# Moving one sample's softmax weights and value sums one expert earlier, and redealing the last additions among the engines

### What is the reference?

```python
x = L0_attn_x                                   # (8, 512, 128)
xn = _layernorm(x)
s = attention_over_heads(xn, Wq, Wdown, Wup, Wout)   # per token, 16 heads x 16 heads of 8: out @ Wout + bout
#   q = xn @ Wq + bq ; k, v = split((xn @ Wdown + bdown) @ Wup + bup) ; rope on q and k
#   att = softmax(einsum('bthd,btgd->bthg', q, k) / sqrt(8)) ; out = einsum('bthg,btgd->bthd', att, v)
# ffn: causal attention along the 8 samples, h1 = xn + proj, layer norm, router,
#      top 2 of 8 experts with capacity 1280, gelu MLP 128 -> 256 -> 128, weighted scatter back
g = silu(h1 + moe_out)
return x + s * g
```

### What was edited?

Sample 6's exponentials follow expert 4 instead of expert 5, and so do the value sums of sample 5. `attention_out(5)` moves from behind expert 7 to ahead of it. Behind expert 7 both halves of `sum_values(7)` now stand together ahead of `attention_out(3)` and `attention_out(6)`. Of the row sums at the end TensorE keeps one sample (3) of two, VectorE takes five (4, 5, 2, 6, 7) instead of four, GpSimd keeps two; the base and last rows are read, and the results stored, in new orders.

```diff
-EXPONENTIAL_AFTER = {1: 4, 3: 5, 5: 6, 6: 7}
+EXPONENTIAL_AFTER = {1: 4, 3: 5, 4: 6, 6: 7}
-SUMS_AFTER = {1: 3, 3: 4, 5: 5}
+SUMS_AFTER = {1: 3, 3: 4, 4: 5}
-OUT_AFTER = {6: (4,)}
+OUT_AFTER = {6: (4, 5)}
-PE_ROWS, POOL_ROWS, DVE_ROWS = {2: 0, 3: 6}, (0, 1), (4, 5, 6, 7)
-BASES_AHEAD = (3, 4)
-BASE_ORDER = (0, 4, 5, 1, 6, 7, 2, 3)
-READ_ORDER = (4, 0, 5, 6, 1, 7, 2, 3)
-SILU_ORDER = (4, 5, 0, 6, 1, 7, 2, 3)
-POOL_GATES, DVE_GATES = (0, 1), (4, 5, 6, 7, 2, 3)
-STORE_ORDER = (4, 5, 0, 6, 7, 1, 2, 3)
+PE_ROWS, POOL_ROWS, DVE_ROWS = {3: 0}, (0, 1), (4, 5, 2, 6, 7)
+BASES_AHEAD = (3, 5)
+BASE_ORDER = (4, 5, 2, 6, 7, 0, 3, 1)
+READ_ORDER = (4, 0, 5, 2, 1, 6, 7, 3)
+SILU_ORDER = (4, 5, 0, 2, 6, 1, 7, 3)
+POOL_GATES, DVE_GATES = (0, 1), (4, 5, 2, 6, 7, 3)
+STORE_ORDER = (4, 5, 2, 0, 6, 7, 1, 3)
...
-            q_read(S - 1)
-            attention_out(5)
             turn_rows(S - 2)
             pe.wait_ge(W["part_kept"], PARTS * E)
             attention_out(2)
+            turn_sums(S - 1)
+            for p in range(2):
+                sum_values(S - 1, p)
             attention_out(3)
-            turn_sums(S - 1)
-            sum_values(S - 1, 0)
             attention_out(S - 2)
-            sum_values(S - 1, 1)
-            tail_start(2)
-            tail_base(2)
+            tail_start(3)
             attention_out(S - 1)
-            tail_sum(2)
-            tail_start(3)
             tail_base(3)
             tail_sum(3)
```

### What does the profiler show before the change?

The page is one execution under the profiler, slowest core; times in us unless marked ns, Lnnn a source line. Parts: engine busy times, 40 slices in busy tenths (PEclk is TensorE's granted clock), DMA queues, the critical chain, the costliest instruction groups (busy, mean ns, idle before and its releaser), DMA issues.

```text
span 369.2 us, 5569 instructions
## 1 busy us (share of the span) xinstructions
PE 297.0 (80%) x1916; PEld 252.8 (68%) x1916; DVE 345.3 (94%) x492; ACT 177.3 (48%) x392; POOL 247.5 (67%) x279
## 2 busy tenths in 40 slices
PE   0656939484955498699997999999999999699983
PEld 0545829383954498598896967968878796467841
DVE  5968999999998979999999889999999999999895
ACT  3648573846282042512212277565757657364231
POOL 2099986685500577777777969777776777726892
PEclk9966567885895689989999999999999999689988
DMA  7499999000000011111111594242423421149386
GB/s 186 113 215 248 277 307 276 7 2 0 2 1 0 31 51 52 58 51 52 59 52 51 158 295 130 80 123 71 137 69 117 144 71 44 50 140 357 105 232 173
DMA packets 62090, 42.32 MB, mean 115 GB/s; under 512 B 5673, under 2 KB 58734, under 8 KB 62062
## 3 DMA queue, kind: packets, MB, share of 16 engines
q1 hardware_dynamic: 57454, 32.45, 33.1%
q0 software_dynamic: 4608, 9.51, 7.6%
HBM read 18.65 MB, written 23.30 MB: 114 GB/s over the span
## 4 chain that ended last, share of the span: by engine, by line
DVE 46%; PE 20%; POOL 15%; issue 8%; SPq 5%; DMA 3%; ACT 3%; DVEq 0%; ACTq 0%; POOLq 0%
DVE prod L343 10%; POOL prod L1417 7%; DVE prod L335 6%; PE banks L1024 5%; DVE score L676 5%; PE banks L1042 4%; DVE score L513 3%; POOL slot_rows L1451 3%; POOL qkv_h L335 2%; DVE score L663 2%; POOL last_rows L1489 2%; PE banks L897 2%; SPq L360 2%; DVE prod L332 2%; PE banks L876 2%
## 5 line engine op out<-in xcount | busy, mean ns | idle before, releaser
L1451 POOL DMA_INDIRECT slot_rows<-rows_all,scatter_at x64 | 61.7, 964 | 44.7 <-DVE scatter_at L650 25.5
L1489 POOL DMA_INDIRECT expert_rows<-flat,to_at x70 | 70.1, 1001 | 23.9 <-issue 17.2
L343 DVE TENSOR_TENSOR prod<-score,banks 128x2048 f32<-128x2048 f32 x28 | 61.9, 2266 | 0.0
L1042 PE MATMUL banks<-c_identf,prod 128*128 128x128 f32 x448 | 51.9, 278 | 2.2 <-DVE prod L343 2.2
L1417 POOL TENSOR_TENSOR prod<-rows_all,block_kv 128x64 f32<-128x64 f32 (+3 forms) x64 | 48.4, 791 | 7.7 <-DVE score L513 7.7
L1042 PEld LDWEIGHTS banks<-c_identf,prod 128*128 128x128 f32 x448 | 50.8, 144 | 2.5 <-DVE prod L343 2.5
L1001 PE MATMUL banks<-flat 128*128 128x512 f32 (+1 forms) x96 | 38.2, 541 | 4.7 <-ACT flat L1315 2.5
L1010 PE MATMUL banks<-flat 128*128 128x128 f32 x320 | 37.0, 275 | 0.0
L1010 PEld LDWEIGHTS banks<-flat 128*128 128x128 f32 x320 | 36.8, 192 | 0.3
L897 PE MATMUL banks<-wx,qkv_h 128*128 128x128 f32 x192 | 27.6, 301 | 8.3 <-DVE xn_all L554 3.9
L1001 PEld LDWEIGHTS banks<-flat 128*128 128x128 f32 x96 | 17.5, 193 | 24.1 <-issue 13.9
(11 more groups left out here) (215 smaller groups left out, 627.8 us busy)
## 6 DMA issues: line engine op xcount, KB each, us to landing
slot_rows<-prod SPq DMA_DIRECT2D x20, 264.0 KB, 6.4
flat<-slot_rows SPq DMA_DIRECT2D x16, 264.0 KB, 3.3
expert_rows<-prod SPq DMA_DIRECT2D x8, 512.0 KB, 5.9
xn_all<-in_x SPq DMA_DIRECT2D x4, 512.0 KB, 4.8
last_rows<-prod SPq DMA_DIRECT2D x4, 512.0 KB, 6.9
flat<-in_w SPq DMA_DIRECT2D x16, 128.0 KB, 2.2
prod<-expert_rows SPq DMA_DIRECT2D x4, 512.0 KB, 7.4
qkv_h<-expert_rows SPq DMA_DIRECT2D x4, 512.0 KB, 7.4
```

Source lines behind the costliest of these rows:

```text
L343: return eng.tensor_tensor(value_pair(a // 2)[:, a % 2, :].rearrange("p (g h d) -> p g h d", g=H, h=H), p.rearrange("p h g -> p g h").unsq ...
L1042: i = M.matmul(head_bank(s, p)[:, a * P:(a + 1) * P], value_pair(p)[:, a % 2, g * D:(g + 1) * D], C["identf"][:], is_transpose=True, start ...
L1451: Q.indirect_dma_start(slots_d, bass.IndirectOffsetOnAxis(ap=scatter_at[:, k, n:n + 1], axis=0), z2x[:, h, s, part], None, element_offset= ...
L1489: Q.indirect_dma_start(expert_d if e < E - 1 else last_d, bass.IndirectOffsetOnAxis(ap=to_at[:, e % 3, a:a + 1], axis=0), ye[:, e % 2, a, ...
```

### How fast was the old version?

| | before |
|---|---|
| median of 3 runs | 372.67 us (371.05 to 372.85) |
| profiled execution | 371.05 us, span 369.2 us |
| mean granted TensorE clock | 0.882 |
| VectorE busy | 345.3 us (94%) |
| TensorE busy | 297.0 us (80%) |
| GpSimd busy | 247.5 us (67%) |
| ScalarE busy | 177.3 us (48%) |

### What was predicted before the run?

The prediction took the kernel to be bound by the chain through expert 7, its scatter, last-row reads and VectorE's final work. Minus 1.5 us for an earlier end, plus 1 for the fifth sample, gave about 372.2 us, range 369.3 to 376.5.

### Faster or slower?

Change in run time: +1.4%.

| | before | changed |
|---|---|---|
| median | 371.86 us (369.9 to 372.85; the three runs of the table above and one more) | 377.1 us (375.87 to 379.04, 4 runs) |
| ratio | | 1.0144, 95% interval 1.0109 to 1.0178 |
| profiled execution | 371.05 us, span 369.2 us | 377.62 us, span 375.8 us |
| granted clock | 0.882 | 0.887 |
| VectorE, TensorE busy | 345.3, 297.0 us | 344.3, 289.7 us |

A forecast was written before the change was run, and what follows sets the result against it.

The forecast's parts named there:

- What ends last: End of kernel: waits run through expert 7's start, copies and scatter (first row group 334.22), then last-row reads and VectorE's final work.
- The moved sums wait 1.9 us and end at 294.5: TensorE behind expert 4: sums wait for sample 5's products; expert 5 starts 9 us later, expert 6 about 2 us later.
- The idle of 2.80 us at 317 shrinks: TensorE, sample 5's division: below 1 us idle, some 5 us slowed work returns, attention_out(5) adds 2.1; expert 7 1.5 us sooner.
- GpSimd's scatters of experts 5 to 7 run back to back: GpSimd from 305: about 12.7 us each plus 2, ending near 345 instead of 346.6.
- Sum: minus 1.5, plus 1: Whole kernel: VectorE's end begins 1 to 1.5 us sooner, its fifth sample adds; about 372.2 us, no real change.
- The strongest way to slower: New 1.9 us idle drops clock to 0.50; sums 9 to 11 us, base reads hit last scatter; 376 us; slower 0.31.
- VectorE's fifth sample: plus 1: VectorE's end: 1.4 us base, 0.8 last rows (1.7 if GpSimd slows it), partly replacing waits for TensorE's two samples.

### Why was the prediction wrong?

The prediction was 372.2 us (369.3 to 376.5), no real change, with faster and unchanged given about the same chance; the measured time is 377.1 us, 1.4% slower, just outside the range and on the side given 0.31.

The main cause: the changed kernel reads back the rows of the first seven experts 10 us later (337.5 instead of 327.3 us), so that these 4.2 MB of reads share the DMA engines with the last expert's scatter. The time from that scatter's last issue to its landing grew from 1.3 to 4.6 us, and the additions of the last expert's rows, and with them the end, wait for it. Shown in both directions: the kernel before, with nothing but a wait that holds these reads until 337.6 us, took 374.77 us, 3.4 us more than before (ratio 1.0091, 1.0053 to 1.0129), with a landing of 4.7 us; the changed kernel with half the bytes in those reads took 374.25 us, about 2.8 us less than the change, with a landing of 1.3 us. The rest of the loss comes from the new deal and orders of the samples: that part alone took 373.81 us, 2.2 us more than before.

Point by point:

- *What ends last: expert 7, its scatter, the last-row reads, VectorE's final work.* Right up to the last-row reads. Behind them the end hangs on GpSimd and not on VectorE: in all eight kernels profiled the span ended 8.1 to 8.2 us after GpSimd's last addition began. From before to after, that addition moved by 6.6 us, as the span did, and VectorE's last one by 4.8.
- *The moved sums wait 1.9 us and end at 294.5; expert 5 starts there.* Nearly: they waited 2.21 us, took 8.87 us instead of 7.15, and expert 5 started at 295.58. Expert 6 came 4.2 us later than before (306.86 against 302.71), where about 2 were expected.
- *The idle of 2.80 us at 317 shrinks and its slow clock goes, so expert 7 is ready some 1.5 us sooner.* The idle and the slow projection went (1.06 us for it instead of 2.08), but the granted clock fell later, to 0.50 at 322 to 324 us. Expert 7's first scatter left 0.56 us later than before, its last one 1.06 us later.
- *GpSimd's scatters of experts 5 to 7 run back to back, from 305 to near 345.* The mechanism was right: its idle moved from 8.22 us ahead of expert 7 to 9.36 us ahead of expert 5. The times were 306.4 and 347.7.
- *Sum: minus 1.5, plus 1.* This is the step that failed. The minus 1.5 let the last-row reads follow the last scatter's end as closely as before; in place of 1.5 us less there were 1.06 us more for the scatter's issue and 3.3 us more for its landing. The same row of scatters that keeps GpSimd busy ends the issue of expert 6's at 334.0 instead of 326.0 us, and with it moves the base reads. The collision was named, but only as a part of the slower case, hanging on the clock; it needs no slow clock. With the new places of the sums, exponentials and attention_out(5) alone, and the end as before, the sums took 7.21 us at full clock, and the program took 375.45 us (ratio 1.0099, 1.0082 to 1.0117).
- *The strongest way to slower, by the clock falling behind the new idle.* The clock did fall in the changed kernel, and the time came near the 376 us of this case, but by another way. With that idle filled by 20 transposes the clock stayed up, the sums took 7.15 us, and the program still took 377.37 us. The sums ended no earlier for it (295.7 us in both), so what the fallen clock costs by itself stays open. The landing of 4.7 us and a loss of 3.4 us came with the added wait alone, where no sums were moved.
- *VectorE's fifth sample: plus 1.* The term was too small, and it missed the path. The end of the change alone cost 2.2 us (ratio 1.006, 1.0038 to 1.0083). In its profile VectorE ended only 0.5 us later (366.18 against 365.68). But ScalarE's silus stand behind VectorE's additions, in order, and GpSimd's last products behind the silus: GpSimd waited 2.5 and 2.1 us for them, and its last addition began 2.3 us later, as much as the span grew. This is read from the trace; no run changed the silu order alone. The order of TensorE's last sums is not the reason: that order alone took 372.53 us, ratio 1.0013 (0.9981 to 1.0044).

The two halves, 3.7 and 2.2 us, make 5.9 us, against 5.4 measured together (ratio 1.0144).

The Trainium skill bears on the collision in the page "DMA: Bandwidth & Descriptors", section "Queues, rings and completion order": each DMA engine takes turns between the queues for which it has work, and a semaphore's increment is a strongly ordered write that lands only after every earlier write of that engine, across its queues. By that rule a scatter behind seven experts' rows of reads completes late even if its own rows are few, and the trace agrees: 4.6 us with the engines' share at 1.08, 1.3 us with it at 0.13. Which part is the turn-taking and which the ordering, no run here tells. With the idle filled the share had fallen to 0.11 at 350.5 us, and the last-row reads still began only at 352.04.

### What carries over to other kernels?

When work is moved between two engines so that a third one's idle time moves, follow what that third engine's last step releases, not only its own end: here the idle in front of the last scatter was what let 4.2 MB of reads pass ahead of it. A small transfer that everything waits for should have the DMA engines to itself; bulk reads belong well ahead of it or behind it, and a single added wait on the bulk's issue shows on the chip what the overlap costs. Work dealt to another engine is to be priced by what stands behind it in the chain that ends last, and not by when that engine ends: VectorE ended 0.5 us later here, and the program 2.3.

### What did the runs show of the hardware that was not expected?

- The landing of the last scatter falls in two groups. With base reads begun by 328.0 us, or halved, it took 1.3 us from the last issue. With all base reads begun at 335.4 to 337.6 it took 4.6 to 5.2 us, wherever in those 2 us they began.
- Expert 6's last scatter, too, took 1.3 us before and 1.3 to 3.5 us in the kernels with the moved sums, with the DMA engines far from full (a share of 0.22 at most in the case of 3.5 us). What sets that stays open.
- The granted clock is no simple function of the idle ahead. It fell in or just behind idles of 2.80, 2.21 and 1.21 us. It did not behind idles of 1.27 us (the sums, exponentials and attention_out(5) moved alone) and 1.72 us (the halved base reads), where the 64 matmuls took 7.21 us. With the end of the change alone the projection behind an idle of 2.93 us still ran at full clock (1.16 us), and the clock fell to 0.50 only near 319 us, 2.4 us after TensorE had begun again. It also fell in the changed kernel at 322 us with TensorE busy over the stretch before (us, busy time of PE, PEld, DVE, ACT and POOL, then PEclk, DMA share, GB/s):

```profile
320.00:322.00 2.00, 2.00 (x10) 1.12 (x10) 1.97 (x2) 0.81 (x1) 1.22 (x5) 0.96 0.06 18
322.00:324.00 2.00, 2.00 (x11) 2.00 (x11) 2.00 (x1) 0.00 (x0) 1.60 (x2) 0.50 0.10 33
```

- The program ends behind GpSimd. Its DRAIN at the exit took 7.93 to 7.94 us in all eight kernels, from the start of its last addition, while those of the other engines took from 0.01 us (SyncE) to 6.1 us (TensorE's queue). Before the change GpSimd's last addition ended 3.3 us ahead of VectorE's (362.3 against 365.7), and the program still ended behind GpSimd's DRAIN. What the 7.9 us are, no run here tells.
- VectorE's additions of 128x512 with both inputs in SBUF take 0.69 us alone and mostly 1.4 to 2.5 us where GpSimd's additions of that size run beside them (2.44 us at 345.32 with the halved base reads). A sample given to VectorE therefore costs more or less by what GpSimd does at that time.
